# Shortening the lag between the two passes of an attention pipeline, with expert tiles started one slot later

### What does this kernel compute?

```python
logits = jnp.einsum('bshd,bkhd->bhsk', q, k) / np.sqrt(hd)
logits = jnp.where(mask[None, None, :, :], -jnp.inf, logits)
attn = jax.nn.softmax(logits, axis=-1)
out = jnp.einsum('bhsk,bkhd->bshd', attn, v).reshape(b, s, d)
...
for e in range(E):
    h = new_gelu(x_flat @ w1[e].T + b1[e])
    out_e = h @ w2[e].T + b2[e]
    output = output + cw[:, e:e + 1] * out_e
```

### What does the change do?

The front pass of an item starts 7 groups later in the slot (`DELAY`), so its last groups run in the next slot; the back pass stays. An item's front and back are then 17 groups apart, not 24. The maxima of item s - 1 are reduced at the start of group 7 of slot s, and turned at that group's end; GpSimd splits them ahead of group 8. The sync engine issues the loads of the parts behind the store and load of the slot's first tile. Tiles run in slots 4 to 13. The 64 scatters, 23 + 24 + 17 in slots 0, 1 and 2, become 11 + 13 with items 0 and 1, 10 in slot 2 and 30 in slot 3. The extra two PSUM banks for the transposed scores come into use 7 groups later.

```diff
+DELAY = 7
-FIRST_SLOT, LAST_SLOT = 3, 13
+FIRST_SLOT, LAST_SLOT = 4, 13
-SPREAD = ((0, 0, 0, 1, 1, 1, 1, 1, 1, 1, 1, 1, 1, 1, 2, 2, 2, 2, 2, 2), (1, 1, 1, 1, 1, 1, 1, 1, 1, 1, 1, 1, 1, 1, 1, 1, 2, 2, 2, 2))
-SCATTER = (1, 1, 2, 2, 2, 2, 2, 2, 2, 1, 0, 0)
+SPREAD = ((0, 0, 0, 0, 1, 1, 0, 1, 1, 0, 1, 1, 0, 1, 1, 0, 1, 1, 0, 1), (0, 1, 1, 0, 1, 1, 0, 1, 1, 0, 1, 1, 0, 1, 1, 0, 1, 1, 0, 1))
+SCATTER = {2: (0, 0, 0, 0, 0, 0, 0, 2, 2, 2, 2, 2), 3: (2, 3, 2, 3, 2, 3, 2, 3, 2, 3, 2, 3)}
...
+def front(s, g):
+    c, part = divmod(s * GROUPS + g - DELAY, GROUPS)
+    return c, range(sum(SHARE[:part]), sum(SHARE[:part + 1])) if 0 <= c < NI else ()
+
+def largest_known(s, g):
+    return s - 1 if g == DELAY and 0 <= s - 1 < NI else None
...
-        last_two = t_at["E", NI - 2, 0, 0]
+        last_two = t_at["E", NI - 2, DELAY, 0]
...
                 for s in range(SLOTS):
+                    for kt in tiles_of(s)[:1]:
+                        store_tile(kt)
+                        if kt + 4 < NTILE:
+                            load_tile(kt + 4)
                     if 0 <= s - 1 < NI:
                         maxima(s - 1)
...
-                    for kt in tiles_of(s):
+                    for kt in tiles_of(s)[1:]:
+                        store_tile(kt)
                         if kt + 4 < NTILE:
                             load_tile(kt + 4)
-                        store_tile(kt)
...
-                    if 0 <= s - 1 < NI:
-                        turn_max(s - 1)
                     for g in range(GROUPS):
-                        units = range(sum(SHARE[:g]), sum(SHARE[:g + 1])) if front else ()
+                        f, units = front(s, g)
...
+                        if largest_known(s, g) is not None:
+                            turn_max(largest_known(s, g))
...
-                        pool.wait_ge(parts, min(s, NI))
+                        pool.wait_ge(parts, min(s - 1, NI))
                         for g in range(GROUPS):
+                            if g == DELAY + 1 and s - 1 < NI:
+                                split_max(s - 1)
                             if s - 2 not in ON_PE and g in DIAG:
                                 causal(s - 2, g)
-                            elif s == 2 or s in GATHER:
+                            elif s in SCATTER or s in GATHER:
                                 pool.wait_ge(t_read, after_t(s - 2, g))
-                            if s == 2:
-                                scatter(SCATTER[g])
+                            if s in SCATTER:
+                                scatter(SCATTER[s][g])
```

More of the change, by code:

```diff
@@ L2373, in ring_tables @@
         back = 0 <= b < NI
-        if 0 <= s - 1 < NI:
-            add(s_at, ("Z", s - 1))
         for g in range(GROUPS):
@@ L2379, in ring_tables @@
                     add(t_at, ("E", b, g, i))
-            units = range(sum(SHARE[:g]), sum(SHARE[:g + 1])) if s < NI else ()
+            f, units = front(s, g)
             for i in units[:1]:
-                add(s_at, ("S", s, i))
+                add(s_at, ("S", f, i))
             for j, kt in enumerate(tiles_of(s)):
@@ L2386, in ring_tables @@
             for i in units[1:]:
-                add(s_at, ("S", s, i))
-            if s == 0 and g == 0:
+                add(s_at, ("S", f, i))
+            if s == 0 and g == DELAY:
                 add(s_at, ("C",))
@@ L2406, in ring_tables @@
                 add(s_at, ("Y", bb, u))
+            if largest_known(s, g) is not None:
+                add(s_at, ("Z", largest_known(s, g)))
     return s_at, t_at
@@ L2839, in _ @@
                 for s in range(SLOTS + 1):
-                    f, b = s, s - 2
-                    front, back = f < NI, 0 <= b < NI
-                    if 0 <= s - 1 < NI:
-                        turn_max(s - 1)
+                    b = s - 2
+                    back = 0 <= b < NI
                     for g in range(GROUPS):
-                        units = range(sum(SHARE[:g]), sum(SHARE[:g + 1])) if front else ()
+                        f, units = front(s, g)
                         if back:
@@ L2849, in _ @@
                             score(f, i)
-                        if back and not front and len(TU[g]) > 2:
+                        if back and not units and len(TU[g]) > 2:
                             scoreT(b, g, 2)
@@ L2855, in _ @@
                             sums(b - 1, GROUPS - 1)
-                        if back and front and len(TU[g]) > 2:
+                        if back and units and len(TU[g]) > 2:
                             scoreT(b, g, 2)
@@ L3221, in _ @@
                 for s in range(SLOTS + 1):
-                    first, b = s, s - 2
-                    if 0 <= s - 1 < NI:
-                        turned_max(s - 1)
+                    b = s - 2
                     for g in range(GROUPS):
-                        units = range(sum(SHARE[:g]), sum(SHARE[:g + 1])) if first < NI else ()
+                        c = largest_known(s, g)
+                        if c is not None:
+                            dve.wait_ge(s_read, s_at["S", c, len(SU) - 1] + 1)
+                            if c >= 2:
+                                dve.wait_ge(s_done, s_at["Z", c - 2] + 1)
+                            dve.tensor_reduce(m[:, c % 2, :], mx[:, c % 2].rearrange("p r e t x -> p (r e t) x"),
+                                              AX_X, ALU.max).then_inc(max_done, 1)
+                        first, units = front(s, g)
                         for i in units[:1]:
@@ L3253, in _ @@
                             residual(x, u)
[L3254 to L3259, removed]
+                        if c is not None:
+                            turned_max(c)
                     for n in GATHER.get(s - 1, ()):
@@ L3321, in _ @@
                 for s in range(SLOTS):
-                    if 0 <= s - 1 < NI:
-                        split_max(s - 1)
+                    if s == 1:
+                        split_max(0)
                     if s < 2:
```

### Where does the old version spend its time?

How to read it: one execution, slowest core, us unless ns; L and a number is a source line. 1 busy time by engine, 2 the same in 40 slices (tenths; PEclk the granted TensorE clock), 3 DMA queues, 4 the chain that set the end, 5 groups by cost and what they waited for, 6 DMA issues and landing times. The chain is left out here.

```text
span 2289.6 us, 32662 instructions
## 1 busy us (share of the span) xinstructions
PE 1897.4 (83%) x10276; PEld 1005.4 (44%) x10276; DVE 1793.6 (78%) x2181; ACT 1385.7 (61%) x2606; POOL 1295.7 (57%) x954
## 2 busy tenths in 40 slices
PE   6798888898888987698985899955788988898886
PEld 5233333333333433244662688832344544444432
DVE  6489999999999999977879899868556665565583
ACT  2666766676766665565353777631576666755666
POOL 5599999999999999902334455446511121111266
PEclk9899999999999998999987899965899999999998
DMA  3244444454544455520020000023322432233112
GB/s 76 95 153 148 152 151 155 152 158 150 157 147 152 147 159 147 157 84 30 1 90 0 1 0 0 0 63 84 119 62 75 126 97 75 87 87 101 50 35 75
DMA packets 156261, 217.53 MB, mean 95 GB/s; under 512 B 31706, under 2 KB 68586, under 8 KB 155498
## 3 DMA queue, kind: packets, MB, share of 16 engines
q1 hardware_dynamic: 152026, 207.41, 29.9%
q0 software_dynamic: 4096, 8.40, 1.4%
HBM read 196.59 MB, written 23.86 MB: 96 GB/s over the span
## 5 line engine op out<-in xcount | busy, mean ns | idle before, releaser
L982 POOL TENSOR_TENSOR m_dBx<-m_du,m_rowB 128x1024 f32<-128x1024 f32 x256 | 604.0, 2386 | 10.0 <-DMA m_rowB<-bc_rows 8.4
L732 PE MATMUL ps<-m_hC,ident 128*128 128x512 f32 x1024 | 516.2, 650 | 104.3 <-DVE m_hC L1064 104.3
L3141 DVE TENSOR_REDUCE a_mx<-ps 128x2 f32<-128x1024 f32 (+2 forms) x320 | 350.6, 1116 | 145.2 <-PE ps L2703 110.0
L2931 ACT ACTIVATE a_pT<-ps 128x512 f32<-128x512 f32 (+2 forms) x640 | 318.4, 558 | 234.4 <-PE ps L2726 207.9
L889 ACT ACTIVATE ps<-m_delta,m_A 128x512 f32<-128x512 f32 x512 | 332.5, 682 | 144.1 <-DVE m_hC L1064 122.9
L732 PEld LDWEIGHTS ps<-m_hC,ident 128*128 128x128 f32 x1024 | 206.3, 208 | 396.6 <-issue 240.4
L3302 POOL TENSOR_SCALAR_AFFINE_SELECT a_pT<-a_pT 128x512 f32<-128x512 f32 x104 | 66.1, 635 | 438.7 <-ACT a_pT L2931 438.4
L1055 DVE TENSOR_TENSOR_SCAN ps<-ps,m_dBx 128x1024 f32<-128x1024 f32 x88 | 201.1, 2285 | 36.0 <-ACT ps L889 35.4
L1064 DVE TENSOR_TENSOR m_hC<-ps,m_rowC 128x1024 f32<-128x1024 f32 x176 | 215.3, 1223 | 16.4 <-issue 0.9
L992 POOL TENSOR_TENSOR m_hC<-m_h,m_rowC 128x1024 f32<-128x1024 f32 x80 | 195.2, 2441 | 45.5 <-DVE m_h L1055 45.2
L1055 DVE TENSOR_TENSOR_SCAN ps<-ps,m_carry,m_dBx 128x1024 f32<-128x1024 f32 x88 | 206.3, 2344 | 8.7 <-ACT m_dBx L914 8.7
(11 more groups left out here) (406 smaller groups left out, 3591.4 us busy)
## 6 DMA issues: line engine op xcount, KB each, us to landing
m_rowB<-bc_rows SPq DMA_DIRECT2D x256, 256.0 KB, 4.0
m_rowC<-bc_rows SPq DMA_DIRECT2D x256, 256.0 KB, 3.5
a_w<-in_L3f_w1T SPq DMA_DIRECT2D x39, 256.0 KB, 2.7
a_w<-in_L3f_w2T SPq DMA_DIRECT2D x39, 256.0 KB, 3.9
expert_rows<-in_zero_rows SPq DMA_DIRECT2D x39, 128.0 KB, 2.7
a_xs<-expert_rows SPq DMA_DIRECT2D x39, 128.0 KB, 2.8
expert_out<-a_y SPq DMA_DIRECT2D x39, 128.0 KB, 3.8
qk_parts<-a_part SPq DMA_DIRECT2D x18, 256.0 KB
```

Source lines behind the costliest of these rows:

```text
L732: mm = pe.matmul(ps[:, bankY + c, :], k.ident[:], hC[:, n % NBUF, c, :], start=False, stop=n % NS == NS - 1)
L982: pool.tensor_tensor(dBx[:, n % NBUF], du[:, i % 2, :, chunk(i, x)], rowB[:, n % 4, :].unsqueeze(1).to_broadcast([P, HALF, CH]), ALU.mult) ...
L2931: act.activation(dst, src, ACT.Exp).then_inc(t_read, 1)
L3141: dve.tensor_reduce(mx[:, c % 2, :, es[0]:es[0] + len(es), t, x // CH], src, AX_X, ALU.max)\
```

### What were the times without the change?

| what | before |
| --- | --- |
| median of three runs | 2293.34 us |
| the profiled execution: its own time, its span | 2291.46 us, 2289.6 us |
| TensorE busy, share of the span | 1897.4 us, 83% |
| VectorE, ScalarE, GpSimd busy | 1793.6, 1385.7, 1295.7 us |
| slot ends (last reduction over the maxima, line 3258), slots 0 to 7 | 1568.75, 1602.35, 1633.00, 1687.55, 1733.28, 1784.84, 1832.64, 1874.81 us |
| the same for slot 15 | 2227.4 us |
| first reduction of scores / end of the span | about 1545 / 2289.6 us |

### What did the forecast say?

Where the change acts, TensorE was taken to mostly bound the kernel, the rest being waiting. The terms -13 - 15 + 4 + 12 gave -12 us, from 2293 to 2281 us, eight times in ten between 2264 and 2300 us.

### Faster or slower?

Change in run time: +1.0%.

| | before | after |
| --- | --- | --- |
| median, ten runs each | 2288.72 us (2277.57 to 2303.23) | 2311.46 us (2308.29 to 2318.57) |
| ratio | | 1.0103, 95% interval 1.0076 to 1.0129 |
| profiled execution: its own time, its span | 2291.46, 2289.6 us | 2308.09, 2306.4 us |

What follows compares the result with a forecast made beforehand.

Steps and rivals of the forecast that it cites:

- Twelve reductions leave the lead, 13 us less: First slots: front-only lead shrinks from 24 groups to 17, so twelve reductions of 1.116 us leave it, 13 us less.
- Scatters and moved tiles, 12 us more: Slots 2 and 3, 85 us, become 29 + 43 + 10 + 15 = 97 us, with moved tiles' later cost counted.
- About 15 of the 20.6 us that TensorE waited before turning maxima come back: Slot ends: maxima complete five groups early, other matrix work ahead of their transpose; about 15 of 20.6 us back.
- The first back-only slot costs 4 us more, for the last item's 12 units: First back-only slot, 23 us, gets the last item's remaining 12 of 20 score units: 4 us more.
- The way to a slower kernel: GpSimd's backlog delays masks and loads, stall grows to 20 us, steady slots give nothing back: 2306 us; slower by over 0.5%: 0.15.

Runs made afterwards that it cites:

- the control: The kernel before, unchanged, executed and traced a second time: 2277.32 us, span 2275.5 us, a single run.

### Why was the prediction wrong?

The forecast was 12 us faster, and the kernel became 22.7 us slower. The largest single cost is the 30 scatters moved into slot 3. In a kernel with the old lag of 24 groups and tiles from slot 4, putting the scatters alone back to their old places took the time from 2298.0 to 2273.29 us, 24.7 us less (22.4 by the ratios to the kernel before, 1.0062 and 0.9964). With them late, TensorE waited in slots 3 and 4 10.9 us for GpSimd's masks and 10.4 us for the first tile's load; with them early, 4.1 and nothing. The second cost is the drain, the slots 16 and 17 in which no new item starts: they took 60.4 us, 42.4 before. There the last item's maxima reach TensorE late, over a chain that goes through VectorE and GpSimd.

The terms of the forecast beside the traces, in us; the two spans differ by a little more than the medians. The kernel before is taken from its second trace (the control), and the lag's own part from the changed kernel against the same code with the old lag:

| term | forecast | measured |
| --- | --- | --- |
| shorter lead, ahead of the tiles | -13 | -11.7 at slot 2, -10.5 at the end of slot 4 |
| late scatters and moved tiles, up to the end of slot 15 | +12 | +11.6 |
| the lag in slots 5 to 15 | -15 | +6.1 |
| slots 16 and 17 | +4 | +18.0 |
| sum | -12 | +25.1, of 24.8 in the whole stage |

The steps of the prediction, one by one:

- *Twelve reductions leave the lead, 13 us less.* Right: 11.7 us at slot 2, and 10.5 still there at slot 4's end. But it was kept only where the scatters were late as well. With the lag changed alone it was lost again by slot 3's end, since the 64 scatters, issued 1.26 us apart, do not end sooner, and item 1's maxima waited behind them for 18.3 us.
- *Scatters and moved tiles, 12 us more.* Right as a sum, 11.6 us by the end of slot 15, and the first tile's wait did move to slot 4 (10.0 us before, 10.2 after). Two large parts stood behind this sum: tiles a slot later with the scatters early gained 15.4 us up to there, and the late scatters cost 27.0. So the change contained a faster kernel, 2273.29 us for 2283.27 (ratio 0.9964, 0.9941 to 0.9987), and the forecast did not see it.
- *About 15 of the 20.6 us that TensorE waited before turning maxima come back.* Wrong, and this is one of the two steps that failed. The wait did go, to 2.0 us, but slots 5 to 15 gave nothing back. With the lag alone changed they took 486.8 us, 484.5 before; in the full change 503.1, and 497.0 in the same code with the old lag. The trace shows where the wait went. In these slots of the kernel before (its second trace) TensorE waited 12.1 us for the maxima's reduction, 20.7 for exponentials, 4.8 for score reductions and 13.1 for masks:

```profile
PE ps L2726 <- ACT a_pT L2931: 20.7, 31, 1.3
PE ps L2752 <- POOL a_pT L3302: 13.1, 30, 1.0
PE ps L2711 <- DVE a_m L3258: 12.1, 11, 2.7
...
PE ps L2698 <- DVE a_mx L3141: 4.8, 12, 0.4
```

and with the lag alone changed:

```profile
PE ps L2745 <- ACT a_pT L2950: 23.8, 45, 1.2
PE ps L2771 <- POOL a_pT L3322: 14.6, 28, 1.3
PE ps L2717 <- DVE a_mx L3160: 12.0, 34, 0.6
```

  In place of the 12.1 us stand 11.8 us of shorter waits: 7.2 more for score reductions, 3.1 for exponentials, 1.5 for masks. The 6.1 us that the lag costs in the full change are waits as well: against the same code with the old lag, TensorE waited 14.1 us for masks in these slots and not 6.4, and 23.8 for exponentials and not 20.6. The numbers show where the time went. That VectorE and ScalarE used to catch up while TensorE stood before the transpose, and now are run up against, is my reading of them, and why the masks come later no run shows.

- *The first back-only slot costs 4 us more, for the last item's 12 units.* Wrong by 14 us, the second step that failed: slots 16 and 17 took 18.0 us more. The units were counted, but not the deadline of their maxima, nor VectorE's additions in front of them. From the reduction over the maxima to the landed parts it took 15.3 us (2250.1 to 2265.4 us): a transpose and its copy, 6.3 us behind two gathers on GpSimd, the split, six loads issued over 3.67 us and 2.2 us of landing. In the slots with tiles the five groups in between lasted long enough, and TensorE did not wait for the parts; at the start of slot 17 it stood for 8.0 us. VectorE's two runs of 16 additions of expert outputs cost the rest of what could be told apart. One stood ahead of the last score reductions: with it moved away, slot 16 up to its fifth group took 9.9 us and not 14.6. The other held GpSimd, first the gather and, with the split put ahead of the gathers, the split's first cast. With all 32 additions left out and the split early, slots 16 and 17 took 50.8 us. Of the 18.0 us, 9.6 were so removed. The 8.4 that stay hold the units themselves, forecast at 4, and a wait of 2.3 us; the rest was not told apart. About 5 us of the 18.0 do not need the shorter lag: the changed code with the old lag took 47.4 us there, since the additions stand ahead of the last maxima in it too.
- *The way to a slower kernel*, GpSimd's backlog with the stall grown to 20 us, and nothing back from the steady slots, 2306 us, came closer than the sum. That nothing came back was right, though the wait that took most of its place was for VectorE's reductions and not, as it said, for ScalarE's exponentials. Its stall was not: it stayed at 10 us, and the missing time arose in the drain. That its time lies near the measured 2311.46 us is in part luck.

### What carries over to other kernels?

When the lag of a pipeline is cut, work out the longest chain from producer to consumer against the shortest stretch that it will ever have, which is the drain, not the steady state. Look at what stands on each queue between the two: GpSimd, off the path before, came onto it because it issues in order and the link of the chain stood behind other work. A wait that is removed is worth only what the next wait behind it leaves, so before it is counted as a gain the waits of the same engine for its partners have to be read with it. When a change has several parts, run each alone: here one part made the kernel 10.0 us faster by itself, and the others hid it. And one trace is one draw: the kernel before differed by 9.6 us in eleven slots between two of its executions, at a granted clock of 0.96 and 0.98.

### What did the runs show of the hardware?

GpSimd's casts were shut out while VectorE ran additions with two operands in SBUF. A cast of 0.28 us took 3.81 us beside 16 such additions (4.27 us) and 8.01 us beside 32 (8.47 us), and ended with them; without them it took 0.30 us. A gather that GpSimd issues took 4.20 us in place of 0.95 beside 16. In seven of the nine traces, fifteen gathers took 2.0 to 4.2 us, all of them beside such additions, and each ended 0.8 us after them; but not each gather was held, as others beside the same additions took 0.95 to 1.06 us. The Trainium skill, in "SBUF — State Buffer", section "SBUF: two separate sides", says that VectorE and GpSimd share one pair of ports as an exclusive lock, which a VectorE operation with two SBUF inputs holds against a GpSimd operation that reads SBUF. The cast agrees with that. The page has the lock held for the whole instruction; here the cast waited through up to 32 separate instructions of about 0.27 us (4.27 us / 16) in a row, so in these measurements the cast's time was that of the whole run of additions.

The granted clock followed the gaps: in slots 3 and 4 it was 0.73 and 0.82 with the late scatters, with TensorE busy 30.33 of 45.5 and 41.40 of 55.0 us, and 0.90 and 1.00 with the early ones (means over each slot; 1.00 is the level of 2.4 GHz, a lower mean has part of the slot at 1.2 GHz). Within slot 4 of the late scatters it was 0.50 in the first 12 us, which hold the stall of 10.4 us, 0.77 in the next 10, and 0.95 in the 33 after them. Part of what a stall of TensorE costs is thus paid behind it: in that slot 4 it was busy 5.2 us longer than with the early scatters, for 14 matmuls more.
